# Where the biases of queries and keys are added, and which engine splits them into hi and lo halves

## Chip, cores and metric

The kernel runs on the 8 cores of one Trainium2 chip, each core with its own example of the batch and no exchange between them. The metric is the device time in microseconds of the slowest core. The profile is that of one execution, on its slowest core.

## What is computed

Per example there are 256 rows of width 128. The reference applies, one after the other:

```python
x = x + tanh(g_xattn[0]) * L0_attention(layernorm(x), ctx_768)      # 16 heads, low-rank terms, 4 extra tokens
x = x + tanh(g_ffn[0])   * L0_experts(layernorm(x))                 # 8 experts, two per row
x = x + tanh(g_xattn[1]) * L1_attention(layernorm(x), ctx_768)      # 8 heads of 16, 512 keys
x = x + tanh(g_ffn[1])   * L1_nodes(layernorm(x))                   # the part below
```

```python
nodes = {-1: inputs}; lind = 0
for c in range(6):
    nsrc = min(c + 1, 5); s = c - nsrc
    q = ew[c, 0] * (nodes[c - 1] @ We[lind + nsrc - 1] + be[lind + nsrc - 1])
    k = ew[c, 1] * (nodes[s] @ We[lind] + be[lind])
    v = ew[c, 2] * (nodes[s + nsrc // 2] @ We[lind + nsrc // 2] + be[lind + nsrc // 2])
    nodes[c] = act_w[c] * mha(q, k, v, Wq[c], Wk[c], Wv[c], Wo[c]) + q    # 8 heads of 16, 256 keys
    lind += nsrc
return layernorm(nodes[5])
```

The attention of the second layer has a bias on its queries and keys too (bq, bk).

## The kernel before, in words

The change touches only what follows the experts: the second layer's attention (round 0) and the six nodes (rounds 1 to 6). Each round has two steps, one for each half of 128 rows, so that step i is round r = i // 2, half t = i % 2; there are 14 steps, of which the last twelve are called node steps here.

Scores are made of two halves of a number, so that a fast matmul type keeps the precision. Queries lie stacked: for a group a of heads the tile `qs` has the hi part on 64 partitions and the lo part (the number less its hi) on the other 64, and the keys in `kpad` are laid out to match. `queries(i)` multiplies with folded weights into PSUM, with the bias first, as a matmul of its own: in round 0 a diagonal of bq against ones, later the bias rows `b_parts` against `one_row`. ScalarE then copies the hi rows (`q_hi_rows`, L1243, two pieces of 64 partitions), VectorE subtracts them from PSUM for the lo rows (`q_lo_rows`, L1613). For the keys of a node `node_keys(c)` does the same with a bias matmul (L1010) and a product (L1012); ScalarE takes the low rows (`key_low`, L1283), VectorE subtracts (`key_mixed`, L1633), and SyncE's queue spreads the result over `kpad` with eight transfers (L433), one round ahead of its use. The first node's keys are made otherwise (`first_keys`), half by half.

Every engine has a hand-written order. In a node step TensorE does: turn units 2 and 3 of the step before, between them `r_scores(i, 0)` and `(i, 1)` (a unit is one pair of heads; four units a step, L926), then values, inverses and values of the step before (L963, L973), scores 2, the output product of the step before (L983), turn 0, scores 3, `queries(i + 1)`, turn 1, and at last the next node's values (t = 0) or keys (t = 1). The wait for the lo rows stands at scores 0 (group a = 0) and scores 1 (a = 1). ScalarE does: odd copy of unit 3 of the step before, exponentials 0 and 1, the node's output, exponential 2, the hi rows of the next queries, the odd copy of unit 1, exponential 3, in t = 1 the low keys. VectorE does: even copy of unit 2 of the step before, maximum 0, `widen` (inverses of the sums, spread for TensorE), maximum 1, inverse and normalization, maximum 2, in t = 0 the mixed keys, maximum 3, even copy of unit 0, the lo rows of the next queries, in t = 0 the value strips. GpSimd makes only the roots of the layer norms in this stage, and before it the widened weights and biases of the first keys (L541, L553).

In round 0 a unit is one head; of 16 units PE takes the scores three ahead, and at unit 10 it waits for the output biases (`f_r_done`) and for the widened inverses of half 0 before it goes on.

## Time and profile before

| | us |
|---|---|
| median of 3 runs | 285.88 (283.02 to 288.55) |
| the profiled execution | 283.91 |
| its span, slowest core | 281.8 |
| spans of the eight cores | 275.1 to 281.8 |
| mean granted clock of TensorE, by core | 0.977 to 0.991 |

The time of a run is some 2 us longer than the span from the first to the last instruction. The span has three parts: to about 96 us the first attention, to about 146 us the experts (which begin with a large transfer), and then the stage of the change, to the end. Engines are PE (TensorE; PEld its weight loads), DVE (VectorE), ACT (ScalarE), POOL (GpSimd), SP (SyncE).

### The profile page before, as it was taken

Reading aid. Unit: us, or ns where it says so; the run is one execution under the profiler, and the core shown is the slowest. Engines: PE = TensorE matmul, PEld = TensorE weight load, DVE = VectorE, ACT = ScalarE, POOL = GpSimd, SP = SyncE. Lnnn points to the kernel's source line nnn. Section 1 sums busy time; section 2 is a strip of 40 time slices with the busy share of each in tenths; the row PEclk is TensorE's granted clock in tenths of the full one; section 3 lists DMA queues with packets and bytes.
Section 4 is the critical chain, followed back from the end, with each engine's and each line's share of the span. In section 5 each row is a group of like instructions: output and inputs, shape, how many; then the busy total and the mean of one; then the engine's idle time right before and its main releaser. Section 6 shows DMA issues by size and latency. Waiting matters only on the chain.

```text
span 281.8 us, 5652 instructions; the slowest of 8 cores (275.1 to 281.8 us)
## 1 busy us (share of the span) xinstructions
PE 248.2 (88%) x1967; PEld 184.4 (65%) x1967; DVE 196.7 (70%) x475; ACT 172.4 (61%) x484; POOL 53.1 (19%) x70
## 2 busy tenths in 40 slices
PE   4896999999999997869995978779989898988974
PEld 1264656666767575869983856566777777766762
DVE  0377678858686647937659885668787869698774
ACT  0334586676563616537438864567888787888770
POOL 1069930440000292065012001000000000000001
PEclk9997999999999999999999999979999999999999
DMA  6993000000027199920000000030030302011000
GB/s 96 264 316 80 0 3 1 2 0 0 2 74 226 40 319 295 296 69 2 0 3 0 2 0 2 1 75 2 2 75 2 77 2 56 22 37 41 2 0 19
DMA packets 7563, 17.67 MB, mean 63 GB/s; under 512 B 1424, under 2 KB 5392, under 8 KB 7152
## 3 DMA queue, kind: packets, MB, share of 16 engines
q1 hardware_dynamic: 7536, 17.31, 22.2%
q8 instruction: 16, 0.26, 0.4%
q14 instruction: 11, 0.09, 0.1%
HBM read 13.51 MB, written 0.13 MB: 48 GB/s over the span
## 4 chain that ended last, share of the span: by engine, by line
PE 65%; DMA 12%; DVE 9%; ACT 7%; issue 5%; SPq 1%; POOL 0%; POOLq 0%; DVEq 0%; ACTq 0%
DMA raw<-in_raw 9%; PE ps L938 7%; PE ps L704 5%; PE ps L721 5%; PE ps L963 5%; PE ps L693 5%; PE ps L926 4%; PE ps L825 4%; ACT pq L1256 3%; PE ps L900 3%; PE ps L806 3%; DMA w_kvc<-in_ctxT 3%; DVE r_nm L1621 2%; PE ps L603 2%; PE ps L618 2%
## 5 line engine op out<-in xcount | busy, mean ns | idle before, releaser
L1256 ACT ACTIVATE pq<-ps,r_nm 128x256 f32<-128x256 f32 (+1 forms) x112 | 55.5, 506 | 4.8 <-DVE r_nm L1621 4.3
L938 PE MATMUL ps<-cst,pq 128*128 128x128 f32 x256 | 39.9, 279 | 10.3 <-ACT pq L1256 9.2
L1621 DVE TENSOR_REDUCE r_nm<-ps 128x2 f32<-128x512 f32 (+1 forms) x64 | 43.5, 685 | 6.9 <-PE ps L926 5.6
L938 PEld LDWEIGHTS ps<-cst,pq 128*128 128x128 f32 x256 | 29.8, 143 | 15.1 <-ACT pq L1256 13.6
L1154 ACT ACTIVATE pq<-ps,nm 128x508 f32<-128x508 f32 x32 | 22.0, 687 | 26.2 <-DVE nm L1449 26.1
L926 PE MATMUL ps<-kpad,parts 128*128 128x256 f32 (+1 forms) x112 | 30.8, 349 | 3.0 <-issue 2.3
L1627 DVE COPY w<-ps 128x512 f32<-128x512 f32 x32 | 21.8, 682 | 7.5 <-PE ps L938 7.3
L1262 ACT COPY w<-ps 128x512 f32<-128x512 f32 x32 | 18.8, 586 | 12.3 <-PE ps L938 11.8
L549 POOL TENSOR_TENSOR rstd<-var_e,cst 128x1 f32<-128x1 f32 x4 | 2.2, 550 | 123.3 <-DVE var_e L1666 123.3
L1256 ACT ACTIVATION_READ_ACCUMULATOR pq<-ps,r_nm 128x1 f32 x112 | 22.8, 204 | 0.0
L704 PE MATMUL ps<-cst,pq 128*128 128x128 f32 x128 | 20.3, 280 | 2.1 <-ACT pq L1154 2.1
L926 PEld LDWEIGHTS ps<-kpad,parts 128*128 128x128 f32 x112 | 17.6, 192 | 6.2 <-issue 5.9
L1449 DVE TENSOR_REDUCE nm<-ps 128x1 f32<-128x508 f32 x32 | 21.6, 675 | 0.0
L721 PE MATMUL ps<-probs,v 128*64 128x256 f32 x128 | 20.2, 402 | 0.0
L704 PEld LDWEIGHTS ps<-cst,pq 128*128 128x128 f32 x128 | 14.6, 144 | 8.0 <-ACT pq L1154 4.0
L1545 DVE SCALAR_TENSOR_TENSOR pq<-w_kvc,ps 128x512 f32<-128x512 f32 x16 | 11.0, 686 | 9.9 <-ACT w_kvc L1228 9.2
L825 PE MATMUL ps<-w,pq 128*128 128x128 f32 x128 | 16.6, 275 | 0.0
L693 PE MATMUL ps<-k_st,q_hi 128*128 128x512 f32 x32 | 15.5, 485 | 0.0
L825 PEld LDWEIGHTS ps<-w,pq 128*128 128x128 f32 x128 | 15.5, 192 | 0.0
L963 PE MATMUL ps<-w,n_v 128*32 128x128 f32 x384 | 15.5, 279 | 0.0
L1243 ACT CAST parts<-ps 64x256 fp32r<-64x256 f32 x28 | 10.3, 366 | 7.9 <-PE ps L900 7.5
L1457 DVE COPY probs<-ps 128x512 f32<-128x512 f32 x16 | 11.0, 687 | 5.8 <-PE ps L704 5.7
(237 smaller groups left out, 505.7 us busy)
## 6 DMA issues: line engine op xcount, KB each, us to landing
raw<-in_raw SPq DMA_DIRECT2D x1, 3840.0 KB, 25.5
kpad<-parts SPq DMA_DIRECT2D x40, 64.0 KB, 2.0
w<-in_w1T SPq DMA_DIRECT2D x1, 2048.0 KB, 9.5
w<-in_w2T SPq DMA_DIRECT2D x1, 2048.0 KB, 10.4
probs<-in_up SPq DMA_DIRECT2D x2, 512.0 KB, 9.5
kpad<-c_k SPq DMA_DIRECT2D x16, 64.0 KB, 6.2
w_qo<-in_w_qo SPq DMA_DIRECT2D x2, 256.0 KB, 8.4
w_qo<-in_w_qo SPq DMA_DIRECT2D x1, 512.0 KB, 11.3
```

Source lines behind the costliest of these rows:

```text
L693: last = mm(ps[:, w % 2, :], q[:, h, 128 * t:128 * t + 128], k_st[:, h, :], start=(n == 0), stop=(n == 1))
L704: last = pe.transpose(ps[:, 2 + w % 2, 128 * k:128 * k + 128], pq[:, w % 4, 128 * k:128 * k + 128], ident)
L721: last = mm(ps[64 * s:64 * s + 64, bank, 0:N], v0[:, k, 64 * h:64 * h + 64], probs[:, h % 4, N * k:N * k + N], start=(k == 0), stop=(k == ...
L825: last = mm(ps[:, 4 + e % 4, c0:c0 + 128], hs[:, n % 3, h, 128 * t:128 * t + 128], w2T[:, c, :], start=(c % 4 == 0 and t == 0), stop=(c % ...
L926: last = mm(ps[:, score_bank(i, u), nk * n:nk * n + nk], qs[:, a, g, 128 * t:128 * t + 128], all_keys(r, 4 * g + j), start=True, stop=True)
L938: last = pe.transpose(ps[:, 2 + u % 2, 128 * n:128 * n + 128], pq[:, at % 4, 128 * n:128 * n + 128], ident)
L963: last = mm(ps[32 * j:32 * j + 32, 6 + t, 256:384], vals[:, k, 2 * j + half, :], r_probs[:, t, p0:p0 + 128], start=(r == 0 and half == 0 a ...
L1154: a.activation(pq[:, w % 4, 0:SM], ps[:, w % 2, 0:SM], ACT.Exp, bias=nm[:, t, h:h + 1], accum_out=a_sum[:, t, h:h + 1]).then_inc(Z["a_exp" ...
L1256: last = a.activation(pq[:, place % 4, nk * n:nk * n + nk], ps[:, score_bank(i, u), nk * n:nk * n + nk], ACT.Exp, bias=r_nm[:, t, h:h + 1] ...
L1449: v.tensor_reduce(nm[:, t, h:h + 1], ps[:, w % 2, 0:SM], AX.X, ALU.max, negate=True).then_inc(Z["a_max"], 1)
L1621: v.tensor_reduce(r_nm[:, t, 4 * g + at[0]:4 * g + at[-1] + 1], ps[:, score_bank(i, u), :].rearrange("p (n k) -> p n k", n=len(at)), AX.X, ...
L1627: v.tensor_copy(r_probs[:, i % TT, 512 * u:512 * u + 512], ps[:, 2 + u % 2, :]).then_inc(Z["copied_even"], 1)
```

## The change

The query bias is no longer a matmul. VectorE adds it while it copies the 128x256 queries out of PSUM into a tile `q_sum` (`q_add`), at the place of the old lo rows, and GpSimd makes the hi and the lo rows from there (`q_split`): hi, lo of one half of the partitions, then hi, lo of the other, each waiting for the one before. The keys go the same way: `key_add` on VectorE at the old place of `key_mixed` (in the first node step one place later), then `key_split` on GpSimd, which stands ahead of the query split of the same step. ScalarE loses both kinds of pieces. For it the bias rows are turned into columns `f_b`, by four small matmuls at `bias_columns`; bq is scaled once on VectorE. Beside this, orders change: the output biases are taken at unit 9 instead of 11, the inverses and the normalization of half 0 are spread over units 10 to 12, half 1 is widened before the last even copy; `first_bias` is cut out of `first_keys` and stands ahead of `queries(2)`, and ScalarE's second node copy stands ahead of the low rows of the first keys.

The diff, cut to its core (the list of semaphores, blank lines and the lines between the edits of a function are left out):

```diff
@@ -141,7 +141,7 @@
 COLUMNS_AT, OUT_BIASES_AT = 3, 6
-TAKE_COLUMNS_AT, TAKE_OUT_BIASES_AT = 5, 11
+TAKE_COLUMNS_AT, TAKE_OUT_BIASES_AT = 5, 9
@@ -302,7 +302,10 @@
         f_q = probs[:, :, :].rearrange("p a b -> p (a b)")[:, 0:NODES * (STACK + D)].rearrange("p (c w) -> p c w", c=NODES)
-        bq_diag = probs[:, 3, 512:768].rearrange("p (g n) -> p g n", g=2)
+        q_sum = probs[:, 2:4, 512:1024]
+        k_sum = q_sum[:, 1, :]
+        q_sum = q_sum[:, 0, :].rearrange("p (t g n) -> p t g n", t=2, g=2)
         one_row = raw_rest[0:64, 0:8].bitcast(F32R)
@@ -312,6 +315,7 @@
+        f_b = sb("f_b", [128, 2, 2, NODES])
         f_v = sb("f_v", [128, NODES])
...
@@ -521,9 +525,6 @@
             g.tensor_tensor(one_row[:, 0:NODES], ident[0:64, 0:NODES], ident[0:64, 32:32 + NODES], ALU.add).then_inc(Z["one_row_done"], 1)
-            for n in range(2):
-                last = g.tensor_scalar(bq_diag[:, n, :], ident, cst[:, C_XQ + n:C_XQ + n + 1], SCALE1, ALU.mult, ALU.mult)
-            last.then_inc(Z["bq_diag_done"], 1)
             rstd_of(ln_var[1], ln_rstd[1])
@@ -543,19 +544,55 @@
+            def q_split(i):
+                t = i % TT
+                cols = slice(128 * t, 128 * t + 128)
+                pool.wait_ge(Z["q_sum_done"], i + 1)
+                for a in range(2):
+                    rows, other = slice(64 * a, 64 * a + 64), slice(64 * (1 - a), 64 * (1 - a) + 64)
+                    g.tensor_scalar(qs[rows, a, :, cols], q_sum[rows, t, :, :], 1.0, 0.0, ALU.mult, ALU.add).then_inc(Z["qt_done"], 1)
+                    pool.wait_ge(Z["qt_done"], 2 * i + a + 1)
+                    g.tensor_tensor(qs[other, a, :, cols], q_sum[rows, t, :, :], qs[rows, a, :, cols].bitcast(F32),
+                                    ALU.subtract).then_inc(Z["qs_done"], 1)
+                    pool.wait_ge(Z["qs_done"], 2 * i + a + 1)
+            def key_split(c):
+                pool.wait_ge(Z["nk_sum_done"], c)
+                if c == 1:
+                    pool.wait_ge(Z["k0_mixed"], TT)
+                else:
+                    pool.wait_ge(Z["nk_pads"], 16 * 8 * (c - 1))
+                g.tensor_scalar(k_low, k_sum, cst[:, C_LOROWS:C_LOROWS + 1], 0.0, ALU.mult, ALU.add).then_inc(Z["nk_low_done"], 1)
+                pool.wait_ge(Z["nk_low_done"], c)
+                g.tensor_tensor(k_mixed, k_sum, k_low.bitcast(F32), ALU.subtract).then_inc(Z["nk_mixed_done"], 1)
+                pool.wait_ge(Z["nk_mixed_done"], c)
             def rstd_step(var_sem, out_sem, t):
...
+            pool.wait_ge(Z["k0_w_done"], 1)
+            q_split(0)
+            q_split(1)
             pool.wait_ge(Z["b_lo_done"], 1)
...
                 rstd_step(Z["x3_var"], Z["x3_rstd"], t)
+            pool.wait_ge(Z["k0_b_done"], 1)
             pool.wait_ge(Z["x3_rstd"], TT)
+            q_split(2)
+            key_split(1)
+            for i in range(3, STEPS):
+                r, t = divmod(i - 1, TT)
+                if t == 0 and 1 < r < NODES:
+                    key_split(r)
+                q_split(i)
             for t in range(TT):
@@ -853,7 +890,12 @@
                 pe.wait_ge(Z["b_lo_done"], 1)
-                pe.transpose(ps[:, 5, 0:NODES], bv_rows, ident[0:NODES, 0:NODES]).then_inc(Z["fb_full"], 1)
+                pe.wait_ge(Z["one_row_done"], 1)
+                for n in range(2):
+                    for g in range(2):
+                        at = NODES * (2 * n + g)
+                        mm(ps[:, 5, at:at + NODES], b_parts[:, n, 128 * g:128 * g + 128], one_row[:, 0:NODES], start=True, stop=True)
+                pe.transpose(ps[:, 5, 4 * NODES:5 * NODES], bv_rows, ident[0:NODES, 0:NODES]).then_inc(Z["fb_full"], 1)
@@ -879,25 +921,13 @@
                 if r == 0:
-                    pe.wait_ge(Z["bq_diag_done"], 1)
-                else:
-                    pe.wait_ge(Z["b_lo_done"], 1)
-                    pe.wait_ge(Z["one_row_done"], 1)
-                    pe.wait_ge(Z["node_done"], i - 1)
-                for g in range(2):
-                    at = ps[:, 6 + t, 128 * g:128 * g + 128]
-                    if r == 0:
-                        mm(at, bq_diag[:, g, :], ones[:], start=(g == 0), stop=False, skip_group_check=True)
-                    else:
-                        mm(at, b_parts[:, 0, 128 * g:128 * g + 128], one_row[:, r - 1:r].broadcast_to((64, 128)),
-                           start=(g == 0), stop=False, skip_group_check=True)
-                if r == 0:
                     pe.wait_ge(xnT_ready[2], 1)
...
                 else:
+                    pe.wait_ge(Z["node_done"], i - 1)
                     w, src = f_q[:, r - 1, 0:STACK], nodes[:, r - 1, cols]
                 for g in range(2):
-                    last = mm(ps[:, 6 + t, 128 * g:128 * g + 128], w[:, 128 * g:128 * g + 128], src, start=False, stop=True, skip_group_check=True)
+                    last = mm(ps[:, 6 + t, 128 * g:128 * g + 128], w[:, 128 * g:128 * g + 128], src, start=True, stop=True)
                 last.then_inc(Z["q_full"], 1)
@@ -984,14 +1014,16 @@
-            def first_keys(t):
+            def first_bias(t):
...
                 pe.wait_ge(Z["k0_w_done"], 1)
-                pe.wait_ge(Z["b_lo_done"], 1)
                 for m in range(4):
...
                        start=(m == 0), stop=False, skip_group_check=True)
+            def first_keys(t):
                 pe.wait_ge(Z["node_done"], t + 1)
@@ -1005,12 +1037,9 @@
                 else:
-                    pe.wait_ge(Z["nk_mixed_done"], c - 1)
+                    pe.wait_ge(Z["nk_sum_done"], c - 1)
                 for g in range(2):
-                    mm(ps[:, 4, N * g:N * g + N], b_parts[:, 1, 128 * g:128 * g + 128], one_row[:, c:c + 1].broadcast_to((64, N)),
-                       start=(g == 0), stop=False, skip_group_check=True)
-                    last = mm(ps[:, 4, N * g:N * g + N], f_k[:, c, 128 * g:128 * g + 128], nodes[:, src, :], start=False, stop=True,
-                              skip_group_check=True)
+                    last = mm(ps[:, 4, N * g:N * g + N], f_k[:, c, 128 * g:128 * g + 128], nodes[:, src, :], start=True, stop=True)
                 last.then_inc(Z["nk_full"], 1)
@@ -1064,6 +1093,8 @@
             output(1)
+            first_bias(0)
+            first_bias(1)
             queries(2)
@@ -1234,15 +1265,6 @@
-            def q_hi_rows(i):
-                r, t = divmod(i, TT)
-                act.wait_ge(Z["q_full"], i + 1)
-                for a_ in range(2):
-                    rows = slice(64 * a_, 64 * a_ + 64)
-                    a.copy(qs[rows, a_, :, 128 * t:128 * t + 128],
-                           ps[rows, 6 + t, 0:256].rearrange("p (g n) -> p g n", g=2)).then_inc(Z["qt_done"], 1)
             def r_exp(i, u):
@@ -1272,18 +1294,6 @@
                     a.activation(o, ps[:, 6 + t, 0:128], ACT.Identity, bias=f_r[:, 1, r - 1:r]).then_inc(Z["node_done"], 1)
-            def key_low(c):
-                act.wait_ge(Z["nk_full"], c)
-                if c == 1:
-                    act.wait_ge(Z["k0_mixed"], TT)
-                else:
-                    act.wait_ge(Z["nk_mixed_done"], c - 1)
-                a.activation(k_low, ps[:, 4, :], ACT.Copy, scale=cst[:, C_LOROWS:C_LOROWS + 1]).then_inc(Z["nk_low_done"], 1)
-            q_hi_rows(0)
-            q_hi_rows(1)
@@ -1301,7 +1311,7 @@
             node_out(0)
-            q_hi_rows(2)
+            node_out(1)
             act.wait_ge(Z["zeroed"], 2)
@@ -1309,13 +1319,10 @@
                 a.activation(k_low, ps[:, 4 + t, :], ACT.Copy, scale=cst[:, C_LOROWS:C_LOROWS + 1]).then_inc(Z["k0_low"], 1)
-                if t == 0:
-                    node_out(1)
                 act.wait_ge(Z["k0_mixed"], t + 1)
...
                                  scale=cst[:, C_MASK:C_MASK + 1]).then_inc(Z["k0_even"], 1)
-            key_low(1)
             for i in range(TT, STEPS):
@@ -1325,12 +1332,8 @@
                 r_exp(i, 2)
-                if i + 1 < STEPS:
-                    q_hi_rows(i + 1)
                 copy_odd(i, 1)
                 r_exp(i, 3)
-                if t == 1 and r + 1 < NODES:
-                    key_low(r + 1)
             copy_odd(STEPS - 1, 3)
@@ -1486,6 +1489,7 @@
             dve.wait_ge(Z["in_csr"], 16)
+            v.tensor_scalar(cst[:, C_XQ:C_XQ + 2], cst[:, C_XQ:C_XQ + 2], SCALE1, None, ALU.mult)
             ew_k = cst[:, C_EW:C_EW + 3 * NODES].rearrange("p (c n) -> p c n", n=3)[:, :, 1]
@@ -1603,15 +1607,13 @@
-            def q_lo_rows(i):
+            def q_add(i):
                 r, t = divmod(i, TT)
-                cols = slice(128 * t, 128 * t + 128)
-                for a in range(2):
-                    rows, other = slice(64 * a, 64 * a + 64), slice(64 * (1 - a), 64 * (1 - a) + 64)
-                    dve.wait_ge(Z["qt_done"], 2 * i + a + 1)
-                    v.tensor_tensor(qs[other, a, :, cols], ps[rows, 6 + t, 0:256].rearrange("p (g n) -> p g n", g=2),
-                                    qs[rows, a, :, cols].bitcast(F32), ALU.subtract).then_inc(Z["qs_done"], 1)
+                bias = cst[:, C_XQ:C_XQ + 2] if r == 0 else f_b[:, 0, :, r - 1]
+                dve.wait_ge(Z["q_full"], i + 1)
+                v.tensor_tensor(q_sum[:, t, :, :], ps[:, 6 + t, 0:256].rearrange("p (g n) -> p g n", g=2),
+                                bias.unsqueeze(2).broadcast_to((128, 2, 128)), ALU.add).then_inc(Z["q_sum_done"], 1)
@@ -1626,11 +1628,12 @@
-            def key_mixed(c):
-                dve.wait_ge(Z["nk_low_done"], c)
+            def key_add(c):
+                dve.wait_ge(Z["nk_full"], c)
                 if c >= 2:
-                    dve.wait_ge(Z["nk_pads"], 16 * 8 * (c - 1))
-                v.tensor_tensor(k_mixed, ps[:, 4, :], k_low.bitcast(F32), ALU.subtract).then_inc(Z["nk_mixed_done"], 1)
+                    dve.wait_ge(Z["nk_mixed_done"], c - 1)
+                v.tensor_tensor(k_sum.rearrange("p (g n) -> p g n", g=2), ps[:, 4, :].rearrange("p (g n) -> p g n", g=2),
+                                f_b[:, 1, :, c].unsqueeze(2).broadcast_to((128, 2, N)), ALU.add).then_inc(Z["nk_sum_done"], 1)
@@ -1680,7 +1683,8 @@
                 dve.wait_ge(Z["fb_full"], 1)
-                v.tensor_copy(f_v[:], ps[:, 5, 0:NODES]).then_inc(Z["f_b_done"], 1)
+                v.tensor_copy(f_b[:, :, :, :].rearrange("p n g c -> p (n g c)"), ps[:, 5, 0:4 * NODES])
+                v.tensor_copy(f_v[:], ps[:, 5, 4 * NODES:5 * NODES]).then_inc(Z["f_b_done"], 1)
@@ -1702,10 +1706,12 @@
-            q_lo_rows(0)
-            q_lo_rows(1)
+            q_add(0)
+            q_add(1)
             units = [(i, u) for i in range(TT) for u in range(UNITS[0])]
             for s, (i, u) in enumerate(units):
+                if s == len(units) - 6:
+                    widen(0)
                 r_row_max(i, u)
@@ -1715,20 +1721,19 @@
                     out_biases()
+                if s == len(units) - 5:
+                    inverse(0)
                 if s == len(units) - 4:
-                    widen(0)
-                if s == len(units) - 3:
-                    inverse(0)
                     normalize(0)
             x3_stats(0)
+            widen(1)
             copy_even(*units[-2])
-            widen(1)
             x3_norm(0)
...
             x3_norm(1)
-            q_lo_rows(2)
+            q_add(2)
@@ -1739,7 +1744,6 @@
                                     cst[:, C_MASK + 1:C_MASK + 2], None, ALU.mult).then_inc(Z["k0_odd"], 1)
-            key_mixed(1)
             for i in range(TT, STEPS):
@@ -1748,16 +1752,18 @@
                 r_row_max(i, 1)
-                if i > TT:
+                if i == TT:
+                    key_add(1)
+                else:
                     inverse(i - 1)
...
                 if t == 0 and 1 < r < NODES:
-                    key_mixed(r)
+                    key_add(r)
                 r_row_max(i, 3)
...
                 if i + 1 < STEPS:
-                    q_lo_rows(i + 1)
+                    q_add(i + 1)
                 else:
```

## Rows read from the trace of the kernel before

**Rows 1.** The page, part 1: busy us (share of the span) and instructions.
```profile
PE 248.2 (88%) x1967; PEld 184.4 (65%) x1967; DVE 196.7 (70%) x475; ACT 172.4 (61%) x484; POOL 53.1 (19%) x70
```

**Rows 2.** Table by stretch, one round: us, busy us (instructions), PE clock, DMA.
```profile
194.50:210.06 15.56, 14.56 (x147) 11.40 (x145) 12.23 (x28) 12.75 (x44) 0.00 (x0) 1.00 0.15 35
```

**Rows 3.** The chain that ended last: start us, us, engine, output, line.
```profile
220.46 0.59 ACT w L1262
...
222.02 0.66 PE ps L938 x4
```

**Rows 4.** Who waited for whom, 190 to 265 us: us in total, times, longest.
```profile
PE ps L938 <- ACT pq L1256: 5.0, 6, 1.0
```

**Rows 5.** Timeline of two steps: start us, us, engine, line, operation [idle before].
```profile
206.85 0.49 PE L926 MATMUL ps<-kpad,parts 128*128 128x256 f32 x2
...
210.06 0.48 PE L926 MATMUL ps<-kpad,parts 128*128 128x256 f32 x2
...
210.58 0.69 DVE L1621 TENSOR_REDUCE r_nm<-ps 128x2 f32<-128x512 f32 x1 [0.45 <-PE ps L926]
...
211.19 0.68 DVE L1627 COPY w<-ps 128x512 f32<-128x512 f32 x1
...
214.72 0.48 PE L926 MATMUL ps<-kpad,parts 128*128 128x256 f32 x2
...
218.16 0.48 PE L926 MATMUL ps<-kpad,parts 128*128 128x256 f32 x2
...
219.48 0.60 PE L938 MATMUL ps<-cst,pq 128*128 128x128 f32 x4
```

**Rows 6.** Same timeline: bias matmuls and the projections behind them.
```profile
210.47 0.43 PE L892 MATMUL ps<-raw_rest,b_parts 64*128 64x128 f32 x2
...
210.84 0.71 PE L900 MATMUL ps<-outT,probs 128*128 128x128 f32 x4
...
211.92 0.37 PE L1010 MATMUL ps<-raw_rest,b_parts 64*128 64x256 f32 x1
...
212.22 0.70 PE L1012 MATMUL ps<-outT,w_kvc 128*128 128x256 f32 x2
```

**Rows 7.** Timeline of VectorE: an addition and a subtraction.
```profile
144.35 0.42 DVE L1603 TENSOR_TENSOR x<-xs,xrow 128x256 f32<-128x256 f32 x1
...
218.15 0.68 DVE L1633 TENSOR_TENSOR parts<-ps,parts 128x512 fp32r<-128x512 f32 x1
```

**Rows 8.** Timeline of GpSimd: hi and lo pairs of the first stage.
```profile
25.55 0.41 POOL L472 TENSOR_SCALAR x_parts<-xnT 128x256 fp32r<-128x256 f32 x1
26.04 0.72 POOL L473 TENSOR_TENSOR x_parts<-xnT,x_parts 128x256 fp32r<-128x256 f32 x1
26.73 0.61 POOL L472 TENSOR_SCALAR c_k<-w_kvc 96x512 fp32r<-96x512 f32 x1
27.43 1.27 POOL L473 TENSOR_TENSOR c_k<-w_kvc,c_k 96x512 fp32r<-96x512 f32 x1
```

**Rows 9.** GpSimd's groups by form: the same widening on 128 and 64 partitions.
```profile
L553 POOL TENSOR_SCALAR c_k<-b_parts 64x512 fp32r<-64x512 f32 x1 | 1.5, 1489 | 6.9 <-DVE b_parts L1693 6.9
L541 POOL TENSOR_SCALAR w_kvc<-w_kvc 128x512 f32<-128x512 f32 x1 | 1.5, 1487 | 0.0
```

**Rows 10.** Timeline, SyncE's queue: the first eight transfers of keys.
```profile
183.17 4.98 SPq L433 DMA_DIRECT2D kpad<-parts  x8
```

**Rows 11.** Timeline: fourth score pair of the first and the last node step.
```profile
185.95 0.78 PE L926 MATMUL ps<-kpad,parts 128*128 128x256 f32 x2
...
271.97 0.48 PE L926 MATMUL ps<-kpad,parts 128*128 128x256 f32 x2
```

**Rows 12.** Timeline: two long idle times of TensorE.
```profile
165.44 0.30 PE L973 MATMUL ps<-cst,r_wide 128*128 128x128 f32 x1 [1.86 <-DVE r_wide L1648]
...
184.85 0.60 PE L926 MATMUL ps<-kpad,parts 128*128 128x256 f32 x2 [2.33 <-issue]
```

**Rows 13.** Tables by stretch: soon after each of these two idle times.
```profile
166.00:168.00 2.00, 2.00 (x38) 1.73 (x31) 0.77 (x3) 0.63 (x2) 0.00 (x0) 1.00 0.00 0
...
186.00:187.00 1.00, 1.00 (x6) 0.78 (x4) 0.41 (x2) 0.79 (x3) 0.00 (x0) 0.50 0.38 87
```

More of the change, by code:

```diff
@@ L339, in build @@
             "fw_psum fw_done b_rows_full b_rows_done fb_full f_b_done fo_psum f_r_done k0_full k0_low k0_mixed k0_even k0_odd "
-            "nk_full nk_low_done nk_mixed_done nk_pads nv_full nv_done "
+            "nk_full nk_sum_done nk_low_done nk_mixed_done nk_pads nv_full nv_done "
             "last_var last_rstd last_out"
```

2 lines of the change are left out of this document (1 added, 1 removed).

## Prediction, made before the change was run

> **What bounds the kernel now.** I read the page first, then the chain of waits, the timeline of two whole steps after the first attention, and the tables by stretch. GpSimd is almost free (19% of the span, ScalarE 61%) [rows 1], and from about 176 us it does nothing until the last two roots. The stage that the change works on is the twelve node steps (rounds 1 to 6, two row halves each). Two of them take 15.57 us, in every round alike; TensorE is the busiest there (14.56 of 15.56 us) [rows 2], so what counts is where it waits. In the chain ScalarE copies an odd block of probabilities at 220.46, does two exponentials, and at 222.02 TensorE turns the block that they made [rows 3]. That wait is the only large one of TensorE in the stretch: 5.0 us in six turns, 0.83 each [rows 4]. ScalarE itself started late because the two hi copies of the next queries stood ahead of the block copy in its order. So the second half of a round hangs on ScalarE, the rest on TensorE's own work; GpSimd is on no path.
>
> I call T the start of a step's fourth score pair. In [rows 5] T is 210.06; VectorE's maximum follows at T+0.52, its next copy at T+1.13, and the copy out of the queries would follow 0.60 later, at T+1.73, if nothing held it. The second score pair of the next step starts at 214.72, T+4.66. From a second pair (206.85) to the fourth of the same step (210.06) are 3.21 us of TensorE work in order, the inverse and the normalization among it. These two pieces make a step.
>
> **What the change removes.** (a) Two bias matmuls ahead of each query pair: 210.47 to 210.84, 0.37 us of TensorE [rows 6], eleven times from the node steps on: 4.1. (b) Two bias matmuls in each of five key projections: 211.92 to 212.22, 0.30 each [rows 6], 3.0 together. (c) ScalarE's hi copies: the block copy behind them starts at 220.46 [rows 3] where the turn that it needs, 219.48 and 0.60 long [rows 5], ends at 220.08; with a hand-over of 0.07 that is 0.31 late, worth 0.31 in the six first halves, 1.9. (d) VectorE's subtraction in two pieces (0.88) becomes one addition. If all that lay on the path and nothing took its place, it would bring 4.1 + 3.0 + 1.9 = 9.0 us.
>
> **What it adds.** The bias is added by VectorE over 128x256 from PSUM. The nearest row is an addition of that size in SBUF, 0.42 us; a subtraction over 128x512 from PSUM is 0.68 [rows 7] and bounds it above, and half of that, 0.34, below. I take 0.43. Then GpSimd makes the halves in four dependent instructions on one row half: hi of rows 0 to 63, lo, hi of rows 64 to 127, lo. The trace has the same pair of operations on 128x256: hi at 25.55, lo at 26.04, end of lo 0.72 later; for 512 columns hi to lo is 0.70 and lo 1.27 [rows 8]. A hi lasts 0.41 by its row and the lo begins 0.49 after it, so a wait on GpSimd's own last result costs 0.08 to 0.09. That the new ones hold 64 partitions should not help: the same widening takes 1.489 us on 64 partitions and 1.487 on 128 [rows 9]. So one split is 0.49 + 0.72 + 0.09 + 0.49 + 0.72 = 2.51 us. That lo writes to other partitions than it reads no row of GpSimd shows; bounds are 2.26 (the four durations without a wait) and 2.9 (0.1 more an instruction). I take 2.51.
>
> The Trainium skill (Perfetto Trace Analysis, GPSIMD Engine Instruction) says to time GpSimd by the spacing of starts, not by the durations shown. By the durations alone a split would be 2.26 us and the sum below 2.8 us smaller; by the spacing, which I use, it is 2.51, and the trace has both in [rows 8].
>
> **Where it lies.** The scores wait for the lo halves, the first pair for the first, the second pair for both. In a plain step: addition from T+1.73 to T+2.16, 0.09 to GpSimd, 2.51 for the split, about 0.06 to TensorE: the second pair starts at T+4.82, and with the 3.21 of TensorE work behind it a step is 8.03 us. TensorE's own work would have reached that pair about 1 us sooner: T+4.66 less 0.37 and 0.60. So it waits, and (a) to (c) are lost in the wait. The other lanes fit: the first pair can go at T+3.5, the first maximum ends by T+4.7, before TensorE wants the inverses at T+6.0.
>
> In the first halves of rounds 2 to 5 the key split stands ahead of the query split in GpSimd's order. VectorE's key addition ends where the key subtraction of before does, 218.15 + 0.68 [rows 7], which is T+0.67 with T = 218.16. GpSimd then needs 0.70 + 1.27 + 0.09 = 2.06, from T+0.76 to T+2.82, so the query split ends at T+5.33 and the step is 5.39 + 3.21 = 8.60 us. The keys' eight transfers leave about 2 us later than before; the first eight took 4.98 us [rows 10], and their readers come at about T+12.4, so they stay hidden.
>
> There are eleven passages from one T to the next. Before, they took 271.97 - 185.95 = 86.0 us [rows 11]. After: seven of 8.03 and four of 8.60, and 0.2 for the extra matmul that the last first half has today too: 56.2 + 34.4 + 0.2 = 90.8. The difference is +4.8.
>
> **The stage in front.** These terms are small and I give them as estimates. First attention: the first score unit waits 0.43 + 0.09 + 0.49 + 0.72 = 1.73 after the queries and the third 3.03; VectorE, which no longer has four subtractions of 0.44 ahead of its first maximum, comes to it at almost the time of before: +0.1. Four small matmuls for the bias columns, between 0 and 0.5: +0.3. The turned order lets the inverses go earlier, ahead of which TensorE idles 1.86 us today [rows 12]; but the output biases, now two units sooner in VectorE's order, wait there for TensorE's third product and hold the maxima behind them by about as much. Between -0.3 and +0.8, taken as +0.3. Widening before the last even copy gives back 0.3. First keys: their bias matmuls now run ahead of the queries, and ScalarE's second node copy ahead of the low rows: +0.3. Then the maximum of the first node step no longer stands behind the first key subtraction (0.68 like its fellow in [rows 7], plus its wait for ScalarE): -0.8. Sum of the front -0.1.
>
> **Sum.** +4.8 - 0.1 = +4.7 us on the profiled execution of 283.9 (span 281.8): 288.6. Its time is 2.0 below the median of the three runs, 285.9, so the forecast for the median is 290.5. Against before 2% is 5.7 us, which is also about what a measurement of this kernel can tell from no change.
>
> **Rivals.**
> 1. The split hides and the 9.0 us come in: 276.9. It would need both halves done about 1.1 us sooner, a split of 1.4 instead of 2.5 us, as would be if 64 partitions cost half. [rows 9] speak against it, and the lo alone is 0.72 twice [rows 8]. 0.12.
> 2. The split is late but by less: an instruction on 64 partitions and two small strides costs 0.1 less each, and the front gains 1 us. Then it ends where before is: 286, between 284 and 287.5. 0.14.
> 3. The clock. TensorE would stand still for almost 2 us in each first half with keys (from about T+2.2 to T+4.1) and again for 0.5. Today it idles 2.33 us ahead of 184.85 [rows 12], and the clock granted soon after is 0.50, the 1.2 GHz level [rows 13]; the passage that begins there runs from 185.95 [rows 11] to 210.06 - 15.57 = 194.49, 8.54 us, against 15.57 - (218.16 - 210.06) = 7.47 for its like in the next round, so 1.07 more. If it fell in each of the four, +4.2 on top: 294.8. Against it: after 1.86 us of idling ahead of 165.44 [rows 12] the clock granted was still 1.00 [rows 13]. 0.10.
> The Trainium skill (TensorE: Matmul & The Clock Gate, the table of the two states) has a stretch of idling bring 1.2 GHz; by that rule, as by [rows 13], rival 3 is possible.
> 4. The forecast, 0.64. Its own range, from the bounds (a split of 2.26 to 2.7 in eleven passages: -2.8 to +2; the front -1 to +1): 287 to 293.5.
>
> The range for the median is 283.5 to 295.5: it leaves out rival 1 and the edges of the others. Faster by over 2% (below 280.2) is rival 1 and little else: 0.13. Slower by over 2% (above 291.6) is rival 3 and some 0.35 of the forecast's cases: 0.33. Within 2%: 0.54.
>
> **What would show it.** In the profile of after: GpSimd busy about 2.3 us for each query split and 1.9 for each key split, some 40 us more in all; TensorE's second score pair waiting for GpSimd's lo at most steps, TensorE idle 1 to 2.5 us a step instead of 0.8 a round; two steps taking 16.1 us without keys and 16.6 with, instead of 15.57; ScalarE no longer waited for by the turns. Wrong if the turns still wait for ScalarE's exponentials, if a lo on 64 partitions lasts well below 0.72, or if two steps take under 15.5.

## The result, and the profile after

The changed kernel takes 296.7 us (median of 4 runs, 295.2 to 299.7) against 284.7 for the kernel before: ratio 1.042, interval 1.031 to 1.053. (Ratios leave out executions in which half of the chip ran slower than the other half, so they can differ a little from the quotient of two medians.) The forecast was 290.5, the range 283.5 to 295.5: slower than even the upper end.

The page of the profiled execution of after (297.4 us), against [rows 1]:

```profile
span 295.6 us, 5599 instructions; the slowest of 8 cores (283.5 to 295.6 us)
...
PE 252.4 (85%) x1929; PEld 187.5 (63%) x1929; DVE 191.6 (65%) x463; ACT 159.6 (54%) x451; POOL 93.9 (32%) x134
...
PEclk9997999999999999999979799799797797987998
...
L956 PE MATMUL ps<-kpad,parts 128*128 128x256 f32 (+1 forms) x112 | 35.0, 388 | 21.3 <-POOL parts L556 16.6
...
L554 POOL TENSOR_SCALAR parts<-probs 64x256 fp32r<-64x256 f32 x28 | 11.2, 400 | 47.9 <-DVE probs L1615 46.3
...
L556 POOL TENSOR_TENSOR parts<-probs,parts 64x256 fp32r<-64x256 f32 x28 | 20.2, 720 | 2.3
```

GpSimd has 40.8 us more and ScalarE 12.8 less. TensorE has 38 instructions fewer and yet 4.2 us more of busy time, which points at its clock: the row of the clock dips again and again in the second half. The waits of 190 to 285 us (engine, line, what it waited for, total, times, longest) have a new first row for TensorE; the turns, which waited 5.0 us for ScalarE in [rows 4], have none:

```profile
PE ps L956 <- POOL parts L556: 16.0, 22, 1.6
```

The eight cores are no longer alike. By core, the table gives from the first query matmul of round 0 (Q) to the first T, from T to T over the eleven passages, and TensorE's time at half clock in falls that begin within these; T is, as ahead, the start of a step's fourth score pair. It is worked out from the starts of the score matmuls (L926, after L956) on each core; from the last T to the end are 9.8 us everywhere. One more fall begins ahead of the first T on every core of after and reaches 1.9 to 3.0 us into the first passage; it is not in the last column.

```
              before: Q to T / eleven passages   after: Q to T / eleven passages / at half clock
core 0        39.2 / 86.5                        39.1 / 99.4 / 20.5
core 1        39.1 / 86.1                        38.8 / 92.0 /  0
core 2        39.2 / 86.5                        39.0 / 97.2 / 13.7
core 3        39.0 / 86.0                        38.8 / 94.5 /  6.8
core 4        39.2 / 86.5                        40.4 / 99.4 / 20.5
core 5        39.1 / 86.1                        38.9 / 98.4 / 17.1
core 6        40.0 / 85.8                        39.4 / 92.0 /  0
core 7        39.1 / 86.0                        40.9 / 92.0 /  0
```

The slowest core was 3 before and is 4 after: 295.6 - 281.8 = 13.8 us. Compared with core 3 of before, its first query matmul starts 0.9 earlier (146.0 against 146.9), the way to T takes 1.4 more, the passages 13.4. Of those 13.4, 6.0 are on every core (92.0 - 86.0), and 7.4 on the cores whose clock falls most.

**The 6.0 on every core.** A plain passage on core 4 (start, duration, engine, line; in brackets the idle time ahead and what ended it):

```profile
212.89 0.48 PE L956 MATMUL ps<-kpad,parts 128*128 128x256 f32 x2
...
214.61 0.42 DVE L1615 TENSOR_TENSOR probs<-ps,f_b 128x256 f32<-128x256 f32 x1
215.19 0.40 POOL L554 TENSOR_SCALAR parts<-probs 64x256 fp32r<-64x256 f32 x1 [6.82 <-DVE probs L1615]
...
215.67 0.72 POOL L556 TENSOR_TENSOR parts<-probs,parts 64x256 fp32r<-64x256 f32 x1
...
216.44 0.51 PE L956 MATMUL ps<-kpad,parts 128*128 128x256 f32 x2 [0.84 <-POOL parts L556]
216.47 0.40 POOL L554 TENSOR_SCALAR parts<-probs 64x256 fp32r<-64x256 f32 x1
216.96 0.72 POOL L556 TENSOR_TENSOR parts<-probs,parts 64x256 fp32r<-64x256 f32 x1
...
217.73 0.51 PE L956 MATMUL ps<-kpad,parts 128*128 128x256 f32 x2 [0.35 <-POOL parts L556]
```

The addition starts at T+1.72 and lasts 0.42, the split runs from 215.19 to 217.68, and the second score pair starts at T+4.84. The next T is 220.96, so the passage is 8.07. The passage after it has the keys in front:

```profile
220.95 0.68 DVE L1635 TENSOR_TENSOR probs<-ps,f_b 128x512 f32<-128x512 f32 x1
...
221.79 0.69 POOL L567 TENSOR_SCALAR parts<-probs,cst 128x512 fp32r<-128x512 f32 x1 [4.11 <-issue]
...
222.57 1.27 POOL L569 TENSOR_TENSOR parts<-probs,parts 128x512 fp32r<-128x512 f32 x1
222.74 0.42 DVE L1615 TENSOR_TENSOR probs<-ps,f_b 128x256 f32<-128x256 f32 x1
...
223.93 0.40 POOL L554 TENSOR_SCALAR parts<-probs 64x256 fp32r<-64x256 f32 x1
224.41 0.72 POOL L556 TENSOR_TENSOR parts<-probs,parts 64x256 fp32r<-64x256 f32 x1
...
225.18 0.51 PE L956 MATMUL ps<-kpad,parts 128*128 128x256 f32 x2 [1.58 <-POOL parts L556]
```

The query sum is there at 223.16, but GpSimd is still busy with the keys until 223.84. TensorE stands for 1.58 us, and once more for the second half (0.35 on cores at full clock). On core 1, whose clock stays up, such a passage lasts 8.74.

**The 7.4 on some.** The same stretch on core 4, by windows (engine times, then the granted clock, DMA share, GB/s):

```profile
204.00:208.00 4.00, 2.27 (x17) 1.69 (x15) 2.52 (x7) 1.54 (x6) 3.57 (x6) 1.00 0.14 31
208.00:212.00 4.00, 3.65 (x39) 2.30 (x39) 1.82 (x6) 2.53 (x9) 0.36 (x1) 0.60 0.39 88
...
224.00:228.00 4.00, 2.61 (x18) 1.99 (x22) 2.05 (x5) 1.51 (x5) 2.17 (x4) 0.73 0.36 81
228.00:232.00 4.00, 4.00 (x42) 2.96 (x35) 1.28 (x4) 1.65 (x7) 0.00 (x0) 0.50 0.23 50
```

On core 4 the clock goes to 0.50, the 1.2 GHz level, behind each of the four waits for a key and a query split, and the work behind it takes longer: the four key passages last 9.99, 10.88, 9.96 and 10.88 us. On core 1 they are 8.74 each, although TensorE waits just as long there, and its clock stays at 1.00:

```profile
216.00:220.00 4.00, 2.49 (x21) 2.09 (x19) 3.29 (x8) 2.64 (x10) 2.91 (x4) 1.00 0.01 2
220.00:224.00 4.00, 3.43 (x45) 2.43 (x45) 2.29 (x6) 2.53 (x9) 1.29 (x3) 1.00 0.45 103
```

```profile
220.22 0.51 PE L956 MATMUL ps<-kpad,parts 128*128 128x256 f32 x2 [1.58 <-POOL parts L556]
```

The passages with keys are not the only ones. Of the 18 falls that begin within the eleven passages of the eight cores, 16 are in passages with keys; two are in the tenth, which has a query split alone: 9.58 us on core 2 and 9.57 on core 3, where TensorE waits 0.97 us for the first pair.

### The profile page after: what moved, and what is told of

Same layout as the page of the kernel before. It is cut to its first block and busy times, and to the rows that moved or that the text cites. A ratio compares the mean times of both kernels' runs of the same rounds, so it can differ in the third digit from the quotient of the medians.

```text
span 295.6 us, 5599 instructions; the slowest of 8 cores (283.5 to 295.6 us)
## 1 busy us (share of the span) xinstructions
PE 252.4 (85%) x1929; PEld 187.5 (63%) x1929; DVE 191.6 (65%) x463; ACT 159.6 (54%) x451; POOL 93.9 (32%) x134
## 5 line engine op out<-in xcount | busy, mean ns | idle before, releaser
L956 PE MATMUL ps<-kpad,parts 128*128 128x256 f32 (+1 forms) x112 | 35.0, 388 | 21.3 <-POOL parts L556 16.6
L968 PE MATMUL ps<-cst,pq 128*128 128x128 f32 x256 | 42.6, 293 | 4.6 <-ACT pq L1278 2.5
L956 PEld LDWEIGHTS ps<-kpad,parts 128*128 128x128 f32 x112 | 20.0, 216 | 30.9 <-POOL parts L556 22.4
L968 PEld LDWEIGHTS ps<-cst,pq 128*128 128x128 f32 x256 | 32.3, 151 | 8.6 <-ACT pq L1278 4.9
L554 POOL TENSOR_SCALAR parts<-probs 64x256 fp32r<-64x256 f32 x28 | 11.2, 400 | 47.9 <-DVE probs L1615 46.3
L1629 DVE COPY w<-ps 128x512 f32<-128x512 f32 x32 | 21.9, 686 | 4.0 <-PE ps L968 3.4
L741 PE MATMUL ps<-cst,pq 128*128 128x128 f32 x128 | 20.6, 283 | 2.3 <-ACT pq L1185 2.3
L556 POOL TENSOR_TENSOR parts<-probs,parts 64x256 fp32r<-64x256 f32 x28 | 20.2, 720 | 2.3
L741 PEld LDWEIGHTS ps<-cst,pq 128*128 128x128 f32 x128 | 14.9, 146 | 8.2 <-ACT pq L1185 4.1
L993 PE MATMUL ps<-w,n_v 128*32 128x128 f32 x384 | 19.0, 326 | 0.0
L518 POOL TENSOR_SCALAR a_wide<-a_inv 128x256 f32<-128x256 f32 x8 | 3.2, 404 | 47.9 <-DVE a_inv L1466 47.9
## 6 DMA issues: line engine op xcount, KB each, us to landing
probs<-in_up SPq DMA_DIRECT2D x2, 512.0 KB, 10.9
```

The costliest lines, as they stand in the source:

```text
L556: g.tensor_tensor(qs[other, a, :, cols], q_sum[rows, t, :, :], qs[rows, a, :, cols].bitcast(F32), ALU.subtract).then_inc(Z["qs_done"], 1)
L741: last = pe.transpose(ps[:, 2 + w % 2, 128 * k:128 * k + 128], pq[:, w % 4, 128 * k:128 * k + 128], ident)
L956: last = mm(ps[:, score_bank(i, u), nk * n:nk * n + nk], qs[:, a, g, 128 * t:128 * t + 128], all_keys(r, 4 * g + j), start=True, stop=True)
L968: last = pe.transpose(ps[:, 2 + u % 2, 128 * n:128 * n + 128], pq[:, at % 4, 128 * n:128 * n + 128], ident)
L993: last = mm(ps[32 * j:32 * j + 32, 6 + t, 256:384], vals[:, k, 2 * j + half, :], r_probs[:, t, p0:p0 + 128], start=(r == 0 and half == 0 a ...
L1629: v.tensor_copy(r_probs[:, i % TT, 512 * u:512 * u + 512], ps[:, 2 + u % 2, :]).then_inc(Z["copied_even"], 1)
```

## The experiments

The theory: two costs lie one on the other. GpSimd's chain now sets the passage, and the waits that it makes let the clock fall on some cores. The rivals: that the falling clock has another cause (the transfers, which run at the same time, or the lighter load), or that most of the loss is in the reordered front. A third, that VectorE runs slower while GpSimd works beside it, the rows speak against: from 190 to 265 us its copy (L1627, after L1629) takes 0.682 us before and 0.687 after, its maximum 0.685 and 0.691. Each ratio below is against the kernel before, measured beside that experiment (medians 284.1 to 284.3 us).

**Filling the key waits.** Six matmuls that nobody reads, between the last turn and the first scores where a key split stands in front:

```diff
+                if t == 1 and 1 < r < NODES:
+                    for _ in range(6):
+                        mm(ps[:, 6, 384:512], ident, ones[:], start=True, stop=True, skip_group_check=True)
                 r_scores(i, 0)
```

> The changed kernel with six extra matmuls (identity times ones, into a PSUM region that nobody reads) that TensorE does in the second halves of rounds 2 to 5, just before the first score pair, where it waits 1.58 us for GpSimd. They add nothing to the result. Theory A (the wait for GpSimd gives 92.0 us over the eleven passages, and the long idle time in the four passages with a key split lets the clock fall on some cores, of which the slowest sets the time): the passages with keys go to 8.74 us on all cores, no stretch at 1.2 GHz between the first and the last node step, slowest core near 286, time near 289, ratio to before 1.015 to 1.02. Theory B (the clock has nothing to do with these waits): cores still show 1.2 GHz there and passages of 10 to 11 us, time 296, ratio 1.04. Theory C (TensorE is itself the bound, so more work costs): slower than 297.

290.6 us, ratio 1.022 (1.016 to 1.027). The key passages are 8.74 to 8.77 on all eight cores; the only falls left in the node steps come in the tenth passage, which has a query split and nothing filled, on four cores (9.4 to 10.2 us there). The passages together are 92.0 to 92.1 on four cores and 93.3 to 94.6 on the others. The ratio is just above what was expected, with these last falls in it. So work put into the wait keeps the clock up with the chain, the data and the transfers as they were.

**The keys' addition earlier on VectorE** (behind maximum 1, ahead of the inverse):

```diff
                 else:
+                    if t == 0 and r < NODES:
+                        key_add(r)
                     inverse(i - 1)
                     normalize(i - 1)
                 r_row_max(i, 2)
-                if t == 0 and 1 < r < NODES:
-                    key_add(r)
```

> The changed kernel with VectorE's key addition of rounds 2 to 5 moved from behind the third maximum to behind the second, so that GpSimd does the key split in the time in which it has nothing else, before the query addition. Theory A: the four passages with keys come down from 8.74 to the plain 8.07, TensorE's wait there from 1.58 to about 0.84, and with it the falls of the clock: T to T over eleven passages 89.4, slowest core near 284, time near 286.5, ratio 1.00 to 1.01. Theory B (the key split in front of the query split is not what sets these passages, VectorE's longer order is): they stay at 8.7.

288.2 us, 1.015 (1.007 to 1.022). Every key passage is 8.07 like the plain ones; on six cores one passage of 9.3 to 9.5 with a fall remains, which was not expected, and the ratio is above the forecast 1.00 to 1.01. The key split ahead of the query split had been the whole extra 0.67 a passage, and with it 12 of the 18 falls are gone. The other six show that a shorter wait can be followed by a fall too. On core 0 the wait, and the windows around it and behind it:

```profile
236.87 0.51 PE L956 MATMUL ps<-kpad,parts 128*128 128x256 f32 x2 [0.97 <-POOL parts L556]
```

```profile
234.00:238.00 4.00, 2.75 (x21) 2.11 (x19) 3.13 (x7) 2.10 (x8) 2.27 (x5) 1.00 0.29 64
238.00:242.00 4.00, 3.83 (x39) 2.52 (x39) 1.66 (x6) 2.38 (x9) 0.11 (x1) 0.57 0.32 73
```

Core 3 has the same wait of 0.97 us in the same passage, and its passage lasts 8.07.

**The queries' addition earlier** (ahead of the even copy of unit 0):

```diff
+                if i + 1 < STEPS:
+                    q_add(i + 1)
                 copy_even(i, 0)
-                if i + 1 < STEPS:
-                    q_add(i + 1)
```

> The changed kernel with VectorE's query addition moved ahead of its even copy of unit 0, so 0.60 us sooner. Theory A (score pair four, maximum, addition, GpSimd's split, score pair two is the loop): the seven plain passages go from 8.07 to about 7.45, those with keys stay at 8.74, since there the query split waits for the key split; falls of the clock in these remain on some cores. Undisturbed cores lose 7 x 0.6 = 4.3 us, slowest core near 291, ratio about 1.02. Theory B (something else holds the steps, as TensorE's order or ScalarE): plain passages stay at 8.07.

289.0 us, 1.016 (1.009 to 1.023). Plain passages fall from 8.07 to 7.48. The key passages stay at 8.74, or at 9.7 to 10.9 where the clock falls: an earlier addition helps nothing while GpSimd is at the keys. Falls are as many as in the kernel after (18), behind waits of 1.25 us for the first pair.

**Both.**

> Both moves together. Theory A: all passages at 7.45 to 7.5, no fall of the clock in the node steps, T to T over eleven passages 82.5 against 86.0 before and 92.0 after; with the 1.2 us that the front gained the kernel comes out faster than before: time near 280.5, ratio 0.98 to 0.985. Theory B (the split on GpSimd cannot be hidden at all): ratio 1.00 or above.

281.1 us, 0.988 (0.981 to 0.994): a little faster than the kernel before, by less than 2%. All passages are 7.48 but for the first (8.03) and the last (7.71), 83.1 together, and on no core does a fall begin in them. The timeline of its slowest core, a plain passage:

```profile
210.32 0.48 PE L956 MATMUL ps<-kpad,parts 128*128 128x256 f32 x2
...
211.44 0.41 DVE L1615 TENSOR_TENSOR probs<-ps,f_b 128x256 f32<-128x256 f32 x1
211.77 0.68 DVE L1629 COPY w<-ps 128x512 f32<-128x512 f32 x1
212.02 0.40 POOL L554 TENSOR_SCALAR parts<-probs 64x256 fp32r<-64x256 f32 x1 [4.98 <-DVE probs L1615]
...
214.58 0.51 PE L956 MATMUL ps<-kpad,parts 128*128 128x256 f32 x2 [0.36 <-POOL parts L556]
```

The addition starts at T+1.12 instead of 1.72, everything behind it is 0.6 earlier, and the second pair starts at T+4.26. GpSimd still ends last, but with its chain a step is now 7.48, where before the steps took 8.10 and 7.48 in turn.

**The front's order changes alone**, on the kernel before (output biases at unit 9, inverse and widening spread, `first_bias` ahead of `queries(2)`, the second node copy and the first keys' last piece moved):

```diff
-TAKE_COLUMNS_AT, TAKE_OUT_BIASES_AT = 5, 11
+TAKE_COLUMNS_AT, TAKE_OUT_BIASES_AT = 5, 9
...
+            first_bias(0)
+            first_bias(1)
             queries(2)
```

> The kernel before with only the order changes of the stage in front (output biases at unit 9, inverses and normalization of half 0 and the widening of half 1 moved, first bias matmuls ahead of the queries, ScalarE's second node copy earlier, first key subtraction behind the second maximum). Biases and splits stay where they were. Theory A: from the first score of round 0 to the fourth pair of the first node step 36.1 to 36.4 us instead of 37.4, and 86.0 behind it as before; 1 us faster, ratio 0.995. If instead the front's gain in the changed kernel (36.1 to 36.5 on cores without a fall of the clock there) came from ScalarE's freed time, this kernel stays at 37.4.

A miss: 286.8 us, 1.011 (1.000 to 1.021), no gain where 1 us was expected. Q to T takes 39.5 to 41.5 us instead of 39.0 to 40.0, with 6.8 to 10.2 us at half clock near the first node step on every core. Without a fall in the attention the queries of the first node step start at Q+28.7 instead of 27.7 and its scores at Q+35.9 instead of 34.7, so up to there the order itself loses about a microsecond. In the changed kernel Q to T is 38.8 on the cores that lose least, so the work that left TensorE and VectorE seems to make up for it; the two weren't parted.

**The keys alone**: queries as before, keys by `key_add` and `key_split` (GpSimd has only these):

```diff
-            q_split(2)
-            key_split(1)
-            for i in range(3, STEPS):
-                r, t = divmod(i - 1, TT)
-                if t == 0 and 1 < r < NODES:
-                    key_split(r)
-                q_split(i)
+            for c in range(1, NODES):
+                key_split(c)
```

> The changed kernel with its queries put back (bias matmuls, hi rows by ScalarE, lo rows by VectorE), so that only the keys go by VectorE's addition and GpSimd's split, with the order changes of the front. Theory A: GpSimd is now on no path of a step, since keys are made a round ahead; TensorE sheds 0.6 us in each second half with a key projection, so the 8.10 passages become 7.5 and the others stay 7.48; 83.5 us over eleven passages, no fall of the clock there, and the front at 36.3: 3.5 us faster than before, ratio about 0.988. Theory B (the split on GpSimd costs wherever it stands): not faster than before.

284.1 us, 0.998 (0.994 to 1.002). In the node steps it does what was expected: the passages that were 8.10 before are 7.48, 83.7 to 84.6 together instead of 86.0. The expected 1.2% is missing because the front, with the new order and the old queries, takes 39.7 to 41.5.

**The queries alone**, keys as before.

> The changed kernel with its keys put back (bias matmul, low rows by ScalarE, subtraction by VectorE), so that only the queries go over GpSimd. Theory A: every passage 8.07 to 8.1, with the key projection's longer stretch hidden in the wait, 89.5 us over eleven, few falls of the clock: slowest core near 284 to 285, ratio 1.01 to 1.015, as the run with the earlier key addition. The difference to the whole change (1.04) is then what the key split in front of the query split costs, and the clock with it.

289.2 us, 1.018 (1.011 to 1.025), a little above the 1.01 to 1.015 expected. Without a fall the passages are 8.07 to 8.13 (8.38 the first, 8.3 the last), 89.6 together, as expected; so it is on three cores. On the other five one passage of 9.4 to 9.5 has a fall, with no key split anywhere, and the eleven take 90.8 to 90.9. Against 86.0 the 89.6 are +3.6, the keys alone were -2.3, and both together are +6.0: 4.7 more than the sum. Of these, 2.4 (92.0 - 89.6) come with the keys in GpSimd's queue ahead of the queries. The other 2.3 are the gain of the keys alone, which is lost once TensorE waits for the query split anyway.

**The second hi on ScalarE**, on top of both additions earlier, so that the split is hi, lo, lo on GpSimd:

```diff
+                    if a == 0:
+                        g.tensor_scalar(qs[rows, a, :, cols], q_sum[rows, t, :, :], 1.0, 0.0, ALU.mult, ALU.add).then_inc(Z["qt_done"], 1)
...
+                        pool.wait_ge(Z["q_hi_one"], i + 1)
...
+                a.copy(qs[64:128, 1, :, 128 * t:128 * t + 128], q_sum[64:128, t, :, :]).then_inc(Z["q_hi_one"], 1)
```

> The kernel with both moves (which ran at a ratio of 0.9875, all passages 7.48), and the hi rows of the second half of the partitions made by ScalarE from the sum instead of by GpSimd. GpSimd's part of the loop is then 0.49 + 0.72 + 0.09 + 0.72 = 2.02 us instead of 2.51. Theory A (the loop over GpSimd still sets 7.48): passages 7.0 to 7.1, 78.5 us over eleven, ratio 0.97. Theory B (at 7.48 TensorE's own order or ScalarE's exponentials have become the bound): passages stay at 7.4 to 7.5, ratio 0.987.

280.2 us, 0.986 (0.978 to 0.994), not to be told from both additions alone (0.988). The passages fell only to 7.30, where 7.0 to 7.1 (or, by the second theory, 7.4 to 7.5) was expected. Its timeline with T = 204.03:

```profile
204.85 0.60 PE L971 MATMUL ps<-cst,pq 128*128 128x128 f32 x4
...
206.31 0.63 PE L971 MATMUL ps<-cst,pq 128*128 128x128 f32 x4 [0.42 <-DVE w L1644]
...
206.99 0.51 PE L959 MATMUL ps<-kpad,parts 128*128 128x256 f32 x2
...
207.72 0.66 PE L971 MATMUL ps<-cst,pq 128*128 128x128 f32 x4 [0.22 <-ACT pq L1287]
...
208.13 0.48 PE L959 MATMUL ps<-kpad,parts 128*128 128x256 f32 x2
```

TensorE waits ahead of one turn for the even copy, which stands behind the moved addition, and ahead of another for the exponential; its score matmuls follow the turns with no idle time of their own. GpSimd is no longer what it waits for, so the rest of its shorter chain brings nothing.

**The waits of the front filled too**, on that kernel: matmuls that nobody reads ahead of the first scores and the first two turns of round 0, and in the first node step.

```diff
+            fill(5, 0)
             for i, u in units[0:LEAD]:
                 r_scores(i, u)
+            fill(4, 2)
```

> The kernel with both moves and the shared hi rows (ratio 0.9857, passages 7.31), with extra matmuls that nobody reads in the waits of the stage in front: 5 ahead of the first score unit, 4 and 3 ahead of the first two turns of round 0, 8 and 6 ahead of the first and the third score pair of the first node step. They add nothing to the result. Theory A (what is left of the spread there is TensorE at 1.2 GHz after these waits): from the first query matmul to the fourth score pair of the first node step 38.8 to 39.5 us on every core instead of 39.5 to 42.0, few or no falls of the clock there, 1.5 to 2 us less on the slowest core, ratio 0.98. Theory B (the falls there have another cause, or the extra matmuls delay the real ones): the front stays at 41 and the ratio at 0.986 or above.

277.9 us, 0.978 (0.974 to 0.983): the lowest time of these runs, though its interval and that of the version without the fill (0.978 to 0.994) overlap. The first passage is 7.30 instead of 7.85 to 8.2, the eleven 80.5 to 80.6, and Q to T is 39.1 on three cores. On the other five the clock still falls once, in the attention, which was not expected, and it is 40.0 to 40.4.

**The same fill on the kernel before.**

> The kernel before with the same extra matmuls in the stage in front. Its cores show one to three falls of the clock there, worth 0.1 to 1 us. Theory A: front 38.5 to 39.0 on all cores instead of 39.0 to 40.0, ratio 0.995 to 1.0. If the extra matmuls cost by themselves, 1.005.

284.2 us, 1.000 (0.996 to 1.003). The first passage is 7.47 on every core instead of 8.3 to 9.0, the eleven 85.0, and Q to T 38.9 on seven cores. Up to 1.5 us in the trace of a core, but nothing in the median; where it went is not settled. (In the profiled execution the slowest core was the one whose first query matmul came latest, at 148.1.) What it does tell: the fill by itself brings the old kernel nothing, so the 2.2% above do not come from the fill by itself; 1.4 of them were there without it.

**The changed kernel, every wait filled**: the front as above, and three matmuls ahead of the first scores of each node step, six where a key split stands in front.

> The changed kernel with extra matmuls in all waits: those of the front, and 3 ahead of the first score pair of each node step, 6 where the key split stands in front. Theory A (the change costs 5 to 6 us through GpSimd's chain on every core, the rest of its 4% is the clock): passages 8.07, 8.74 and 8.3 on all cores with no fall, 92.0 over eleven, front 38.8 to 39.3, slowest core about 286 to 287, ratio 1.015 to 1.02. Theory B (the clock is a small part): 1.03 or more.

289.8 us, 1.015 (1.010 to 1.021). All eight cores now have the passages that after shows without a fall, 8.07 to 8.09 and 8.74 to 8.76 (8.3 the last), 91.8 together, and no fall in them. Between Q and the first T the clock still falls once on five cores (39.8 to 40.1 us there, 38.7 to 38.8 on the others). The windows of core 4, around one key split (201.4 to 203.5):

```profile
200.00:204.00 4.00, 3.85 (x33) 3.69 (x34) 3.85 (x8) 2.79 (x10) 2.37 (x3) 1.00 0.00 0
204.00:208.00 4.00, 3.40 (x48) 2.49 (x47) 2.02 (x5) 2.14 (x8) 1.84 (x3) 1.00 0.40 88
208.00:212.00 4.00, 4.00 (x38) 3.50 (x29) 2.60 (x5) 2.89 (x11) 0.38 (x1) 1.00 0.22 47
```

This parts the loss: with the chain as it is and the clock held in the node steps, 1.5% (1.0 to 2.1); the other 2.7 of the 4.2 points (3.1 to 5.3) went with the clock. The transfers run as in the kernel after (0.40 and 88 GB/s in the second line), so they alone do not make the clock fall.

## Why the prediction was wrong

**The parts that held.** The addition at T+1.73 to 2.16: T+1.72 to 2.14. A split of 2.51: 2.49. The second pair at T+4.82: T+4.84. A plain step of 8.03: 8.07. That 64 partitions are no faster: 0.40 and 0.72, as for 128 in [rows 8]; and lo into other partitions costs nothing extra. The key split of 2.06 ahead: 2.14, with the second pair at T+5.52 (forecast 5.39) and the step 8.74 (forecast 8.60). The wait for ScalarE gone: yes. The front -0.1: -0.2 on the cores that lose least there (38.8 against 39.0 to 39.2). The eleven passages come to 92.0 instead of 90.8: 0.34 in the first (8.37, which still has part of the low clock behind the wait ahead of it; filled, it is 8.07), 0.56 in the four with keys, 0.20 in the five plain ones, 0.07 in the last. These 1.2 us would have left the forecast within its own range; with the clock held in the node steps the ratio is 1.015, and the forecast's was 290.5 / 285.9 = 1.016. That the front's sum came out is partly luck: its four terms for the new order add up to -0.5, and the order alone, on the kernel before, made Q to T at least 0.4 us longer (39.5 against 39.2).

**The step that failed** is rival 3, in its chance and in its price. I gave a falling clock behind the key splits 0.10 and 4.2 us. It fell on five of eight cores in the profiled execution, and the slowest core sets the time: all four executions of the changed kernel took over 295 us. The chance rested on one row: after 1.86 us of idling the clock was still 1.00 [rows 12, 13]. That was one core. The trace of before has the same wait of the same kernel on core 6:

```profile
163.62 0.30 PE L973 MATMUL ps<-cst,r_wide 128*128 128x128 f32 x1 [1.86 <-DVE r_wide L1648]
```

```profile
164.00:166.00 2.00, 2.00 (x37) 1.69 (x31) 0.56 (x3) 0.12 (x1) 0.00 (x0) 0.76 0.00 0
166.00:168.00 2.00, 2.00 (x10) 1.83 (x9) 1.53 (x3) 1.82 (x5) 0.00 (x0) 0.50 0.00 0
```

The same 1.86 us, and the clock fell. The row that I took as evidence against was one outcome of two. With four such waits on each of eight cores, a fall somewhere was the likely case, and rival 3 should have been the forecast. And I looked for falls only behind the key splits: those in the tenth passage and in the kernel with the queries alone follow waits of 0.97 us.

The price was too low as well. I took 1.07 a passage from one in which the clock was at half for 2.5 us (the fall of 3.4 us began 0.9 ahead of its T). On core 4 two of the four lasted 9.97 on average (+1.2), but two ran 6.8 us at half clock, lasted 10.88 (+2.1) and carried 0.3 into the next. That makes 7.4 instead of 4.2. The dearer kind stood in the trace of before too: core 0's first passage is 8.97 with 6.8 us at half clock, core 3's 8.53 with 3.4. Between Q and the first T, cores 4 and 7, with more falls than the others, took 1.6 and 2.0 us longer, which no step of mine had.

The Trainium skill (TensorE: Matmul & The Clock Gate, A second HAM failure mode: psum-queue depth-cycling) tells of a kernel whose short idles between groups of matmuls make the clock swing between its two levels, at a cost in throughput. Cores 0, 2, 4 and 5 show the same picture here: idles of 1.58 and 0.35 us, and 13.7 to 20.5 us at half clock. That case should have spoken against the forecast, beside the rule on idling that I named.

**Rivals 1 and 2**: no. GpSimd's rows are as long as those of before, and TensorE waits for it 22 times ahead of a score pair, 16.0 us in all.

**What stays open**: why the same wait, of 1.86, 1.58 or 0.97 us, is followed by a fall on one core and not on another; where within the front the reordering loses; and what limits the fill on the kernel before. The runs show that work in the waits prevents most falls; none was made that shortens a key wait without moving the passage as well.

## What to carry to other kernels

When work that the next step waits for moves to a slower, idle engine, its start has to move too: the same split cost 4.2% with its inputs late (1.5% with the clock held in the node steps), and gained 1.2% with two additions one to three operations earlier, with no other change. The keys alone, used a round later, gained in the node steps where they stood. Where a change makes the busiest engine wait once a loop, read the clock behind such waits on every core of the trace before, not on the slowest alone, since one bad core sets the time. And a piece of work that fits an idle engine by itself may not fit ahead of another in its queue: keys alone gained 2.3 us in the node steps, and in front of the queries they cost 2.4.

## What the hardware showed that was not expected

- **One wait, two outcomes.** A wait of 1.58 us for GpSimd, with TensorE busy 2.3 to 2.6 of the 4 us around it, was followed by the 1.2 GHz level on core 4 and not on core 1, of one execution. A wait of 0.97 us was followed by it on core 0 and not on core 3 in the run with the keys' addition earlier. Six small matmuls in the wait of 1.58 us kept the passages with keys at 8.74 to 8.77 us, without a fall, on all eight cores.
- **GpSimd against VectorE.** A two-input operation from SBUF to SBUF on 128x512 took 1.27 us on GpSimd (L569); VectorE's addition of that size from PSUM 0.68 (L1635). The Trainium skill (GPSIMD Engine Reference, 4.1 Engine selection) puts GpSimd at about half the speed for two inputs, and the rows agree (1.9 times). For one input it has GpSimd at roughly line rate, and L567's 0.69 on 512 columns beside the 0.68 of VectorE's copy (L1629) fits that. The widenings of [rows 9] don't: they have one input too and took 1.49 on 512 columns. They give their instruction one arithmetic operation where L567 gives two. L537 of the kernel before does so too and took 0.60 us on 128 columns, where the hi of [rows 8], with two operations, took 0.41 on 256.
